# Six adding scatters of a fused graph and expert kernel, issued later and from another buffer

## What was changed

The adding scatters of the odd tiles 27, 29, 31, 33, 35 and 37 leave steps 18 to 23 and are issued in the tail, in the order 39, 27, 40, 29, 41, 31, 42, 33, 43, 35, 44, 37, 45, and on. The bucket scatters of the last two row tiles stand behind 27 and behind 31. The outputs of the six tiles go to `xs`, in places where the first rows lay, once those are stored. The row numbers `y_idx` get a column for each tile.

```diff
+    LATE = list(range(FIRST - 15, FIRST - 4, 2))
+    TAIL = [a for pair in zip(range(FIRST - 3, FIRST - 3 + len(LATE)), LATE) for a in pair]
+    ADDS = [a for a in range(FIRST - 3) if a not in LATE] + TAIL + list(range(FIRST - 3 + len(LATE), MT))
+    def added(a):
+        return ADDS.index(a) + 1
...
+        def outputs_of(a):
+            if a in LATE:
+                return xs[:, LATE.index(a) * D:(LATE.index(a) + 1) * D]
+            return y[:, a % NY * D:(a % NY + 1) * D]
...
             def add_rows(a):
                 pool.wait_ge(m_y, a + 1)
-                if a:
-                    pool.wait_ge(m_sum, 16 * a)
+                if added(a) > 1:
+                    pool.wait_ge(m_sum, 16 * (added(a) - 1))
...
-                    out=out, out_offset=bass.IndirectOffsetOnAxis(ap=y_idx[:, k:k + 1], axis=0),
-                    in_=y[:, k * D:(k + 1) * D], in_offset=None, compute_op=ALU.add).then_inc(m_sum, 16)
+                    out=out, out_offset=bass.IndirectOffsetOnAxis(ap=y_idx[:, a:a + 1], axis=0),
+                    in_=outputs_of(a), in_offset=None, compute_op=ALU.add).then_inc(m_sum, 16)
...
-                if a:
+                if a and a - 1 not in LATE:
                     add_rows(a - 1)
...
-            add_rows(FIRST - 3)
+            for a in TAIL[0:2]:
+                add_rows(a)
             to_buckets(NT - 2)
-            add_rows(FIRST - 2)
-            add_rows(FIRST - 1)
+            for a in TAIL[2:6]:
+                add_rows(a)
             to_buckets(NT - 1)
-            for a in range(FIRST, SURE):
+            for a in ADDS[ADDS.index(FIRST):SURE]:
                 add_rows(a)
...
             def rows_back(a):
...
                 dve.wait_ge(m_o, a + 1)
-                if a >= NY:
-                    dve.wait_ge(m_sum, 16 * (a - NY + 1))
+                if a in LATE:
+                    dve.wait_ge(x1_out, 16 * (LATE.index(a) + 1))
+                elif a >= NY and a - NY not in LATE:
+                    dve.wait_ge(m_sum, 16 * added(a - NY))
```

More of the change, by code:

```diff
@@ L138, in gnn_moe @@
         xe, xe_t = sb("xe", NX * ROW), sb("xe_t", 2 * KD * P)
-        y, y_idx = sb("y", NY * D), sb("y_idx", NY, I32)
+        y, y_idx = sb("y", NY * D), sb("y_idx", MT, I32)
         ps_agg = bank("ps_agg", 2)
@@ L360, in add_rows @@
                     pool.wait_ge(trash_out, 16)
-                k = a % NY
                 pool.indirect_dma_start(
-                    out=out, out_offset=bass.IndirectOffsetOnAxis(ap=y_idx[:, k:k + 1], axis=0),
-                    in_=y[:, k * D:(k + 1) * D], in_offset=None, compute_op=ALU.add).then_inc(m_sum, 16)
+                    out=out, out_offset=bass.IndirectOffsetOnAxis(ap=y_idx[:, a:a + 1], axis=0),
+                    in_=outputs_of(a), in_offset=None, compute_op=ALU.add).then_inc(m_sum, 16)
             for i in range(NT - 1):
@@ L393, in _ @@
                     add_rows(a)
-                    pool.wait_ge(m_sum, 16 * a + 16)
+                    pool.wait_ge(m_sum, 16 * added(a))
                     pool.sem_inc(carried, 1)
@@ L718, in rows_back @@
             def rows_back(a):
-                k, w = a % NY, a % NW
-                at, back = y[:, k * D:(k + 1) * D], xe[:, a % NX * ROW:(a % NX + 1) * ROW]
+                w = a % NW
+                at, back = outputs_of(a), xe[:, a % NX * ROW:(a % NX + 1) * ROW]
                 dve.wait_ge(m_o, a + 1)
-                if a >= NY:
-                    dve.wait_ge(m_sum, 16 * (a - NY + 1))
+                if a in LATE:
+                    dve.wait_ge(x1_out, 16 * (LATE.index(a) + 1))
+                elif a >= NY and a - NY not in LATE:
+                    dve.wait_ge(m_sum, 16 * added(a - NY))
                 dve.tensor_tensor(at, ps_o[:, 0, 0:D], wx[:, w * WX + AT_B2:(w + 1) * WX], ALU.add).then_inc(m_yb, 1)
-                dve.tensor_copy(y_idx[:, k:k + 1], back[:, D:D + 1])
+                dve.tensor_copy(y_idx[:, a:a + 1], back[:, D:D + 1])
                 dve.wait_ge(m_yb, a + 1)
```

## What the kernel has to compute

```python
def gnn(x, src, dst, w, w_nbr, w_own, bias):          # 3125 nodes, 50000 edges, 256 columns
    h = x @ w_nbr
    return segment_sum(w[:, None] * h[src], dst) + x @ w_own + bias

x = x + gnn(layernorm(x), ...)
# 8 experts, hidden 1024, two for each row
xt = layernorm(x)
top_p, top_idx = top_k(softmax(xt @ Wr + br), 2)
y_e = gelu((xt * ln_g[e] + ln_b[e]) @ W1[e] + b1[e]) @ W2[e] + b2[e]
x = x + sum over the two chosen experts of (top_p / sum(top_p)) * y_e
```

## Baseline

| | |
|---|---|
| time, median of 3 runs | 787.96 us (787.26 to 788.04) |
| profiled execution, its own time | 788.4 us |
| profiled execution, span | 786.5 us |
| TensorE busy (matmul) | 678.9 us, 86% |
| GpSimd busy | 521.3 us, 66% |
| VectorE busy | 465.8 us, 59% |
| ScalarE busy | 250.5 us, 32% |
| gathers `G<-tab,idx`, 368 | 355.3 us on GpSimd, 966 ns each |
| adding scatters `out<-y,y_idx`, 55 | 89.1 us on GpSimd, 1620 ns each |
| bucket scatters, 50 | 49.8 us on GpSimd, 995 ns each |

### One profiled run, no edit

The page is one execution under the profiler, slowest core; times in us unless marked ns, Lnnn a source line. Parts: engine busy times, 40 slices in busy tenths (PEclk is TensorE's granted clock), DMA queues, the critical chain, the costliest instruction groups (busy, mean ns, idle before and its releaser), DMA issues. The chain is left out here.

```text
span 786.5 us, 16038 instructions
## 1 busy us (share of the span) xinstructions
PE 678.9 (86%) x4820; PEld 642.8 (82%) x4820; DVE 465.8 (59%) x2552; ACT 250.5 (32%) x756; POOL 521.3 (66%) x524
## 2 busy tenths in 40 slices
PE   0346679999989999998999999999899989999991
PEld 0346579999889998987998998889898988899990
DVE  7746766556755775565568555855575556774010
ACT  3731122333222423241333333333323242333440
POOL 7643777777777777777777777777777776221220
PEclk9968879999999999998999999999999999999996
DMA  9995666766575667566666766576567565566630
GB/s 293 343 266 220 234 228 189 239 198 205 177 242 164 216 201 238 174 193 216 189 208 179 242 217 183 177 242 208 160 211 240 174 189 193 168 197 192 219 82 11
DMA packets 59082, 159.50 MB, mean 203 GB/s; under 512 B 10928, under 2 KB 36784, under 8 KB 50928
## 3 DMA queue, kind: packets, MB, share of 16 engines
q1 hardware_dynamic: 29856, 93.17, 34.5%
q0 software_dynamic: 29136, 65.23, 30.3%
HBM read 136.80 MB, written 21.56 MB: 201 GB/s over the span
## 5 line engine op out<-in xcount | busy, mean ns | idle before, releaser
L306 POOL DMA_INDIRECT G<-tab,idx x368 | 355.3, 966 | 122.0 <-issue 110.9
L940 PE MATMUL ps_agg<-S,G 128*128 128x128 f32 x1568 | 203.3, 289 | 53.4 <-DMA G<-tab,idx 30.3
L940 PEld LDWEIGHTS ps_agg<-S,G 128*128 128x128 f32 x1568 | 195.2, 204 | 58.2 <-DMA G<-tab,idx 34.9
L860 ACT ACTIVATE hid_t<-ps_h,wx 128x128 f32<-128x128 f32 x440 | 125.8, 368 | 345.1 <-PE ps_h L1014 345.1
L1014 PE MATMUL ps_h<-xe_t,wx 128*128 128x128 f32 x1760 | 209.6, 278 | 0.0
L1014 PEld LDWEIGHTS ps_h<-xe_t,wx 128*128 128x128 f32 x1760 | 205.9, 194 | 1.7
L1030 PE MATMUL ps_o<-w_sb,hid_t 128*128 x880 | 201.3, 382 | 0.1
L1030 PEld LDWEIGHTS ps_o<-w_sb,hid_t 128*128 128x128 f32 x880 | 164.6, 192 | 20.9 <-issue 0.3
L362 POOL DMA_INDIRECT out<-y,y_idx x55 | 89.1, 1620 | 82.7 <-DVE y L727 59.5
L492 DVE TENSOR_SCALAR S<-iota_f,rel,wgt_sb 128x128 f32<-128x128 f32 x392 | 130.0, 362 | 0.0
L724 DVE TENSOR_TENSOR y<-ps_o,wx 128x256 f32<-128x256 f32 x55 | 23.4, 425 | 133.8 <-PE ps_o L1030 128.9
(11 more groups left out here) (118 smaller groups left out, 573.9 us busy)
## 6 DMA issues: line engine op xcount, KB each, us to landing
wx<-W1x SPq DMA_DIRECT2D x55, 1158.0 KB, 6.3
w_sb<-W SPq DMA_DIRECT2D x8, 1024.0 KB, 10.9
xe<-buckets SPq DMA_DIRECT2D x55, 129.0 KB
G<-tab,idx POOLq DMA_INDIRECT x368
xs<-x SPq DMA_DIRECT2D x5, 640.0 KB, 9.8
tab<-wx SPq DMA_DIRECT2D x5, 640.0 KB, 7.0
out<-xs SPq DMA_DIRECT2D x25, 128.0 KB
buckets<-pad SPq DMA_DIRECT2D x8, 129.0 KB, 8.4
```

The source lines that it names most:

```text
L306: pool.indirect_dma_start(out=to, out_offset=None, in_=rows, in_offset=bass.IndirectOffsetOnAxis(ap=at, axis=0)).then_inc(done, 16)
L860: act.activation(hid_t[:, (k * KH + j) * P:(k * KH + j + 1) * P], ps_h[:, j // 4, j % 4 * P:(j % 4 + 1) * P], ACT.Gelu, bias=wx[:, w * WX ...
L940: last = pe.matmul(ps_agg[:, g % 2, d * P:(d + 1) * P], G[:, s * D + d * P:s * D + (d + 1) * P], S[:, s * P:(s + 1) * P], start=(k == 0 an ...
```

## A guess before measuring

The tail's chain of landings was to bound the kernel: 681 + 84 (links) + 2.5 (branches) = 767.5 us for the last scatter, 2.7 us sooner than 770.20, the end unchanged; so 785.3 us, between 779.5 and 790.5.

## Timing with the edit

New time over old: 1.0094, so slower.

| | before | after |
|---|---|---|
| time, median | 788.0 us (787.26 to 789.44, 4 runs) | 795.67 us (794.65 to 796.45, 4 runs) |
| span of the profiled execution | 786.5 us | 794.6 us |
| TensorE busy | 678.9 us | 677.6 us |
| GpSimd busy | 521.3 us | 519.4 us |
| adding scatters in the tail | 16 | 22 |

The ratio of after to before is 1.0094, 95% interval 1.0074 to 1.0114: slower by 7.7 us between the medians.

The account below looks back on a forecast made before the run.

Parts of the forecast that it names:

- the gain of the steps: In the 27 us steps, TensorE waits 10.0 us for gathered rows; without the first wait, about 8 us could be won.
- GpSimd's 11.6 us: In the steps, six fewer adding scatters, each 1.64 us and 0.30 us of issue, take 11.6 us from GpSimd.
- the mechanism that takes it back: In the tail, 22 adding scatters instead of 16, each waiting for the landing before; this chain becomes the limit.
- the length of a link: In the tail behind tile 42's scatter, 15 links taken at 5.6 us each, from samples of 6.03 and at most 5.42 us.
- GpSimd's branches: At the last tiles, GpSimd's branches were estimated to add 2.5 us to the chain.
- the start of the chain: First adding scatter of the tail at about 646.4 instead of 657.96 us; tile 42's at about 681 instead of 686.58.
- free room: Early in the tail, some extra scatters were to fall into GpSimd's waits, of which the longest is 8.92 us.
- The other side: In the tail, links of 6.03 us throughout, with branches: last scatter about 774, time about 792 us; slower by over 0.2%, chance 0.22.
- places in `y`: Rival for the tail: places in `y` hold VectorE and TensorE; with own places, 788 us or less; no chance given.

## Looking back

### Why the prediction was wrong

**The main cause.** The kernel became 7.7 us slower because each adding scatter waits until the one before has landed, and the change puts 22 of them into the tail instead of 16. With all 22 issued there, but the six moved ones adding into another table under a semaphore of their own, the kernel took 778.61 us; with the one chain it took 795.67 us. The work and the bytes are the same, so the order by landing alone is worth about 17 us. How long the chain's links are beside the weight loads decides whether it fits: with those loads cut, the one chain of 22 took 780.58 us.

**What was right: the gain of the steps.** The prediction said that six scatters fewer would let TensorE start the tail about 8 us sooner, bounded by its waits for gathered rows and not by GpSimd's 11.6 us. It came 8.66 us sooner, and the waits fell from 10.0 to 2.5 us, which is 7.5 us of it. With the six scatters left out the kernel took 779.03 us, 8.6 us less than the 787.66 us of the kernel before, measured beside it.

**What was right: the mechanism that takes it back.** The prediction named the chain of landings as the new limit of the tail, with 15 links behind the scatter of tile 42; a link is the time from the issue of one adding scatter to the issue of the next. The chain that ended last now runs through the landings.

**The step that failed: the length of a link.** The prediction took 5.6 us a link, between one measured 6.03 us and one bound of 5.42 us, plus 2.5 us for GpSimd's branches, and so 86.5 us for the 15 links. They took 94.45 us, 6.30 us each with the branches. The miss is in the first ten, in whose stretch the weight loads go out: they took 66.75 us, 6.68 us each, instead of 56. The last five took 27.70 us with their branches, less than the 30.5 us forecast. With the weight loads of the late tiles cut from 1158 KB to 134 KB, the first nine took 4.85 us each instead of 6.52 us, and the kernel 780.58 us instead of 795.67 us.

The two links of the kernel before were taken as the ends of a range, though nothing in its trace said that they were, and the prediction did not ask what else moved in those microseconds. They run from 686.58 to 692.61 and from there to 698.03. The weight loads about them, in the timeline of SyncE of the kernel before:

```profile
682.50 0.33 SPq L224 DMA_DIRECT2D wx<-W1x  x1
...
690.24 0.82 SPq L224 DMA_DIRECT2D wx<-W1x  x1
...
697.49 0.33 SPq L224 DMA_DIRECT2D wx<-W1x  x1
```

No load was issued within 2 us of the start of either link. In the kernel after, five of the first ten links began within 0.04 us of a load, and these took 7.03 to 8.05 us; the one with no load issued in it or in the 7 us before it took 4.46 us.

This is in line with the Trainium skill, "DMA: Bandwidth & Descriptors", section "SWDGE vs HWDGE vs iDMA", under "Issuing engines are not separate DMA queues": transfers issued by different engines run on the same 16 DMA engines and interleave. The trace agrees as far as it goes: a landing took 6.58 us beside a weight load and 3.82 us with none about.

**A smaller miss: the start of the chain.** The first adding scatter of the tail went at 646.35 us, as forecast (646.4). The places among the bucket scatters behind it looked like free room, since GpSimd waited up to 8.92 us there. The scatter of tile 42 was forecast at 681 us and went at 684.13 us: the six links up to it took 37.78 us instead of 34.6 us. The first of them, tile 39 to tile 27, took 7.93 us (646.35 to 654.28), and the link from the scatter of tile 29 to that of tile 41 took 8.30 us (663.92 to 672.22). A wait of GpSimd for VectorE has room for an instruction of 1.9 us; it has less for a link that ends with a landing. The sum of both misses is the whole miss of the last scatter: 3.1 us at the start and 7.95 us in the links make 11.1 us, 778.58 instead of 767.5 us.

**The other side was seen, and too short.** The prediction gave 6.03 us for every link as the strongest way to a slower kernel, at about 792 us. That way came, with longer links, and 795.67 us lies outside the range of 779.5 to 790.5 us. The chance of 0.60 for faster rested on a link under 5.8 us, which is (770.20 - 681 - 2.5) / 15.

**What was not the cause.** VectorE waited 34.7 us for places in `y`, the largest wait in its list. With a place for each tile of the tail that wait was gone, and the kernel took 794.74 us. Here the large wait followed from the chain and cost nothing of its own.

What stays open: whether the weight loads lengthen a link by their reads, by their writes or by their place in the queues. No run parts these, and none moves a load's start while it keeps its bytes. A version with fewer than six late scatters was not tried.

### What to carry to other kernels

Work that is ordered by landing has two prices: its engine's time for the issue, and the round trip to the landing. Moved off a stage that is bound by issue, it is cheap where it came from and dear where it goes, if the round trip is what limits there. Before moving it, count the links of the tail and multiply by a round trip measured beside the same traffic. Here 21 links of 6.30 us took 132.2 us from the first adding scatter of the tail to the last, where the kernel before had 15 links and 112.2 us.

Two or three samples of a round trip are no range. Look up what was moving during each of them.

### What the runs showed of the hardware

An adding scatter of 128 rows of 1 KB, issue included, landed in 3.74 to 3.87 us in four of five cases with no other large transfer about, in 5.01 us in the fifth, and in 6.58 us beside a 1158 KB weight load. From one issue to the next such a link was 4.46 us at best, both where the weight loads were cut (710.25 to 714.71) and in the kernel after where no load had been issued for 7 us (723.48 to 727.94), and up to 8.30 us in the kernel after. GpSimd's own part of it in the tail hardly changed, 1.55 to 1.68 us.

By the Trainium skill, "DMA: Bandwidth & Descriptors", section "Anatomy of one DMA — SWDGE (gpsimd) path", a DMA takes about 2.0 us plus its bytes over 436 GB/s. For 131 KB that would be 2.3 us, an estimate from the page. The quiet landing, 3.82 us from the start of the issue, is longer. Without GpSimd's 1.56 us, 2.3 us are left; but the page counts the making of descriptors as a small part of its 2 us, so the trace agrees with the figure only for what comes behind them. The landing beside a load leaves 4.9 us (6.58 less 1.65) and does not agree.

GpSimd needed 1.5 us from a landing to its next issue where it reads a tile's flag and branches (759.95 to 761.45). Four of the last five links hold such a piece.
